# Attention over 8 x 8 windows: heads on even and odd partitions, zero-padded copies of the keys, queries masked on GpSimd

**Trace summary.** The page is one execution under the profiler, slowest core; times in us unless marked ns, Lnnn a source line. Parts: engine busy times, 40 slices in busy tenths (PEclk is TensorE's granted clock), DMA queues, the critical chain, the costliest instruction groups (busy, mean ns, idle before and its releaser), DMA issues. The chain is left out here.

```text
span 3080.4 us, 75296 instructions
## 1 busy us (share of the span) xinstructions
PE 2592.0 (84%) x25687; PEld 1342.1 (44%) x25687; DVE 2351.8 (76%) x4486; ACT 1874.3 (61%) x3692; POOL 930.5 (30%) x880
## 2 busy tenths in 40 slices
PE   1049888888888898888898888885999994999999
PEld 1014444444444444444444444442444451555555
DVE  5748888888888888888888888887999975556551
ACT  4527777777777777777777777774555554334331
POOL 2004444434444444444444444442222223000000
PEclk9989999999999999999999999997999995999999
DMA  6833333333333333333333333337677646333411
GB/s 230 300 101 77 81 80 80 80 80 80 80 80 80 80 80 80 80 80 80 80 78 76 77 79 80 79 80 170 175 178 183 174 119 199 85 126 90 149 43 47
DMA packets 255605, 329.30 MB, mean 107 GB/s; under 512 B 170112, under 2 KB 221952, under 8 KB 254400
## 3 DMA queue, kind: packets, MB, share of 16 engines
q1 hardware_dynamic: 250480, 323.98, 40.7%
q10 hardware_dynamic: 4560, 2.48, 0.4%
q0 software_dynamic: 384, 1.00, 0.1%
HBM read 140.88 MB, written 100.59 MB: 78 GB/s over the span
## 5 line engine op out<-in xcount | busy, mean ns | idle before, releaser
L902 POOL TENSOR_TENSOR p_lo<-p,p_hi 128x512 f16<-128x512 f32 x576 | 673.3, 1169 | 1128.5 <-ACT p_hi L841 1119.7
L960 DVE TENSOR_SCALAR qblk<-q_st,mask 128x384 f16<-128x384 f16 x1164 | 490.2, 481 | 3.1
L968 DVE TENSOR_REDUCE mx<-ps 128x8 f32<-128x512 f32 x582 | 390.9, 685 | 94.3 <-PE ps L690 85.3
L840 ACT ACTIVATE p<-ps 128x512 f32<-128x512 f32 x576 | 342.8, 595 | 159.4 <-PE ps L715 151.9
L709 PE MATMUL ps<-qblk,k_hi 128*64 128x512 f16 x1152 | 233.7, 402 | 149.7 <-DMA qblk<-qblk 124.3
L841 ACT ACTIVATE p_hi<-ps 128x512 f16<-128x512 f32 x576 | 341.1, 592 | 18.1 <-issue 18.1
L633 PE MATMUL ps_l<-slab_lo,wl_hi 128*128 128x384 f16 x882 | 294.3, 334 | 0.0
L634 PE MATMUL ps_l<-slab_hi,wl_lo 128*128 128x384 f16 x882 | 294.2, 334 | 0.0
L632 PE MATMUL ps_l<-slab_hi,wl_hi 128*128 128x384 f16 x882 | 294.2, 334 | 0.0
L1462 PE MATMUL ps_c<-z_hi,w_hi 128*128 128x384 f16 (+1 forms) x864 | 283.2, 328 | 11.6 <-DVE z_lo L1654 11.6
L1464 PE MATMUL ps_c<-z_hi,w_lo 128*128 128x384 f16 (+1 forms) x864 | 282.8, 327 | 0.0
(11 more groups left out here) (182 smaller groups left out, 6382.1 us busy)
## 6 DMA issues: line engine op xcount, KB each, us to landing
qblk<-qblk SPq DMA_DIRECT2D x194, 384.0 KB, 4.7
xb<-in_x SPq DMA_DIRECT2D x4, 4608.0 KB, 15.6
local_d<-loc SPq DMA_DIRECT2D x48, 384.0 KB, 4.2
attn_d<-o_t SPq DMA_DIRECT2D x48, 384.0 KB, 6.1
o_in<-attn_d SPq DMA_DIRECT2D x128, 144.0 KB, 3.7
l_in<-local_d SPq DMA_DIRECT2D x128, 144.0 KB, 3.7
taps<-in_bands SPq DMA_DIRECT2D x32, 576.0 KB, 5.0
dw_d<-d_out SPq DMA_DIRECT2D x32, 576.0 KB, 4.2
```

The costliest lines, as they stand in the source:

```text
L840: act.activation(p32[w % SLOTS][:], ps_2[w % 2][:], ACT.Exp)
L902: pool.tensor_tensor(p_lo[w % SLOTS][:], p32[w % SLOTS][:], p_hi[w % SLOTS][:], ALU.subtract).then_inc(s_plo, 1)
L960: last = dve.tensor_scalar(qblk[s % 2][hh][:, h], src, mask[:, h:h + 1], None, ALU.mult)
L968: dve.tensor_reduce(mx[:, w * HALF:(w + 1) * HALF], ps_1[w % 2][:].rearrange("p (h j) -> p h j", h=HALF), AX.X, ALU.max).then_inc(s_max, 1)
```

**Old kernel.**

| what | before |
|---|---|
| median of 3 runs (lowest, highest) | 3082.02 us (3072.18, 3084.09) |
| the profiled execution: its time, its span | 3082.23 us, 3080.4 us |
| busy over the span: PE, DVE, ACT, POOL | 84%, 76%, 61%, 30% |
| exponentials of a window (L840), whole program | 576, so 96 units |
| low parts of the exponentials (L902) between 1000 and 1400 us | 124 of 1169 ns, so 20.7 units and 19.35 us for one |
| from the start of one value product (L731 to L733, 36 columns) to the next | 0.025 us (1012.51, 1012.54, 1012.56) |
| from one pair of v products (L655, 64 columns, two column tiles) to the next | 0.03 us (1011.20, 1011.25, 1011.28) |
| from one pair of score products (L709 to L715, 512 columns) to the next | 0.21 to 0.22 us (1011.51, 1011.73, 1011.94) |
| from one convolution product (L632 to L634, 384 columns) to the next | 0.16 to 0.17 us (1012.79, 1012.95, 1013.12) |
| eight DMA issues of the key blocks on the SyncE queue | 5.92 us |
| two DMA issues of the query blocks on that queue; issue to landing | 1.17 us; 4.5 us |

**Task.**

```python
qkv = _conv(xp, w_qkv, 0)
qkv = qkv.reshape(B, 3, nh, dh, hh, ws, ww, ws)
qkv = qkv.transpose(1, 0, 4, 6, 2, 5, 7, 3).reshape(3, B * hh * ww, nh, ws * ws, dh)
q, k, v = (qkv[0], qkv[1], qkv[2])
dots = jnp.einsum('wnid,wnjd->wnij', q, k) * scale
...
attn = jax.nn.softmax(dots + bias[None], axis=-1)
out = jnp.einsum('wnij,wnjd->wnid', attn, v)
```

**Patch.** The weights of q and k are ordered so that the two heads of a pair lie on alternate partitions (`woven`). `qblk` now has four places, one for each pair of heads, for both halves at once: four masked copies of 768 columns per unit, all on POOL. What separates the heads of a pair is the key operand: DMAs copy the even and the odd partitions of the keys into tiles whose other rows stay zero (`kz_hi`, `kz_lo`), and each score product is made twice with 256 columns. The high part of q for the row maxima is copied by DMA in place of a second ACT write. The projections of q and k read the window-ordered copies, which POOL makes one unit earlier and in two buffers. Values are weighted per head, with 64 stationary columns and 18 moving ones, two heads in two column tiles, so that both heads come out in the same columns, and the normalisation, the turning of the result and its ACT copy work on 128 partitions.

```diff
 
         mid = top.enter_context(ExitStack())
...
-        q1 = [[tile(mid, f"q1_{s}{i}", [P, UN], F16) for i in range(2)] for s in range(2)]
-        k_lo = [[tile(mid, f"k_lo{s}{i}", [P, UN], F16) for i in range(2)] for s in range(4)]
+        q1 = [tile(mid, f"q1_{s}", [P, 2, UN], F16) for s in range(2)]
+        kz_lo = [[tile(mid, f"kz_lo{s}{g}", [P, 2, UN], F16) for g in range(2)] for s in range(2)]
...
+
+            def woven(dst):
+
+                return dst.rearrange("p (r d q) -> p r q d", r=4, d=DH)
 
...
 
 
             kblk = [tile(ctx, f"kblk{s}", [P, 2, HALF, UW, PIX], F16) for s in range(2)]
-            qblk = [[tile(ctx, f"qblk{s}{i}", [P, HALF, UW, PIX], F16) for i in range(2)] for s in range(2)]
-            qblk2 = [[tile(ctx, f"qblk2{s}{i}", [P, HALF, UW, PIX], F16) for i in range(2)] for s in range(2)]
+            qblk = [tile(ctx, f"qblk{s}", [P, FOUR, 2, UN], F16) for s in range(2)]
+            qblk2 = [[tile(ctx, f"qblk2{s}{g}", [P, FOUR, 2, UN], F16) for g in range(2)] for s in range(2)]
             slab_hi = [tile(ctx, f"slab_hi{i}", [P, WS + 2, WP], F16) for i in range(2)]
             slab_lo = [tile(ctx, f"slab_lo{i}", [P, WS + 2, WP], F16) for i in range(2)]
-            yw_hi = tile(ctx, "yw_hi", [P, UW, PIX], F16)
-            yw_lo = tile(ctx, "yw_lo", [P, UW, PIX], F16)
-            q_st = [[tile(ctx, f"q_st{s}{i}", [P, UN], F16) for i in range(2)] for s in range(2)]
-            k_hi = [tile(ctx, f"k_hi{s}", [P, 2, UN], F16) for s in range(4)]
+            yw_hi = [tile(ctx, f"yw_hi{i}", [P, UW, PIX], F16) for i in range(2)]
+            yw_lo = [tile(ctx, f"yw_lo{i}", [P, UW, PIX], F16) for i in range(2)]
+            q_st = [tile(ctx, f"q_st{s}", [P, 2, UN], F16) for s in range(2)]
+            k_hi = [tile(ctx, f"k_hi{s}", [P, 2, UN], F16) for s in range(2)]
+            k_lo = [tile(ctx, f"k_lo{s}", [PIX, 2, UN], F16) for s in range(2)]
+            kz_hi = [[tile(ctx, f"kz_hi{s}{g}", [P, 2, UN], F16) for g in range(2)] for s in range(2)]
             mx = tile(ctx, "mx", [P, UW * HALF], F32)
             SLOTS = 3
             p32 = [tile(ctx, f"p32_{i}", [P, HALF * PIX], F32) for i in range(SLOTS)]
             p_hi = [tile(ctx, f"p_hi{i}", [P, HALF * PIX], F16) for i in range(SLOTS)]
             p_lo = [tile(ctx, f"p_lo{i}", [P, HALF * PIX], F16) for i in range(SLOTS)]
-            recip = tile(ctx, "recip", [P, 12, 2], F32)
+            recip = tile(ctx, "recip", [P, 24], F32)
             o_n = [tile(ctx, f"o_n{i}", [P, 3, PIX], F32) for i in range(2)]
             o_t = [tile(ctx, f"o_t{i}", [P, WS, W], F32) for i in range(2)]
             loc = [tile(ctx, f"loc{i}", [P, WS, W], F32) for i in range(2)]
...
                 def copy_queries(m, s):
 
-                    sp.wait_ge(s_qblk, 3 * m + 3)
-                    for hh in range(2):
-                        sp.dma_start(qblk2[s % 2][hh][0:PIX].rearrange("p h w i -> p (h w i)"),
-                                     qblk[s % 2][hh][0:PIX].rearrange("p h w i -> p (h w i)")).then_inc(s_qblk2[s % 2], 16)
+                    sp.wait_ge(s_qblk, m + 1)
+                    for g in range(2):
+                        sp.dma_start(qblk2[s % 2][g][0:PIX].rearrange("p h i n -> p (h i n)"),
+                                     qblk[s % 2][0:PIX].rearrange("p h i n -> p (h i n)")).then_inc(s_qblk2[s % 2], 16)
 
                 def block_keys(n, s):
 
                     sp.wait_ge(s_hi, 6 * n + GK + 2)
                     for h in range(HALF):
-                        rows_ = slice(h * DH, (h + 1) * DH)
+                        first = h // 2 * 2 * DH + h % 2
+                        rows_ = slice(first, first + 2 * DH - 1, 2)
                         sp.dma_start(kblk[s % 2][rows_, :, h].rearrange("p i w x -> p i (w x)"),
-                                     k_hi[s % 4][rows_]).then_inc(s_kblk[s % 2], 16)
+                                     k_hi[s % 2][rows_]).then_inc(s_kblk[s % 2], 16)
+
+                def copy_keys(m, s):
+
+
+                    if past(6 * m - 6):
+                        sp.wait_ge(s_p2, 6 * m - 6)
+                    for g in range(2):
+                        sp.dma_start(kz_hi[s % 2][g][g:P:2].rearrange("p i n -> p (i n)"),
+                                     k_hi[s % 2][g:P:2].rearrange("p i n -> p (i n)")).then_inc(s_kz[s % 2], 16)
+                        sp.dma_start(kz_lo[s % 2][g][g:PIX:2].rearrange("p i n -> p (i n)"),
+                                     k_lo[s % 2][g:PIX:2].rearrange("p i n -> p (i n)")).then_inc(s_kz[s % 2], 16)
+
+                def copy_hi_queries(n, s):
+
+                    sp.wait_ge(s_hi, 6 * n + GQ + 2)
+                    sp.dma_start(q1[s % 2][0:PIX].rearrange("p i n -> p (i n)"),
+                                 q_st[s % 2][0:PIX].rearrange("p i n -> p (i n)")).then_inc(s_q1[s % 2], 16)
 
                 def store(dst, b, n0, src, signal):
                     sp.dma_start(dst.rearrange("b c h w -> b c (h w)")[bass.ds(b, 1), :, bass.ds(n0, WS * W)]
                     t = b * (ROWS // 2) + j
                     for s in range(STEP):
...
 
                 def project(n, s, g):
 
-                    i = (s // 2) % 2
                     bank_ = ps_p
+                    if g == 0:
+                        pe.wait_ge(s_yw, 2 * n + 2)
                     if g < GV:
                         tq, hh = (1, g - GK) if g < GQ else (0, g - GQ)
-                        out = bank_[:, 0:UN].rearrange("p (w r c) -> p w r c", w=UW, r=WS)
-                        split3(out, wqk_hi[:, tq, hh].rearrange("p a b -> p (a b)"),
+                        split3(bank_[:, 0:UN], wqk_hi[:, tq, hh].rearrange("p a b -> p (a b)"),
                                wqk_lo[:, tq, hh].rearrange("p a b -> p (a b)"),
-                               windows(slab_hi[i], s), windows(slab_lo[i], s)).then_inc(s_proj, 1)
+                               yw_hi[s % 2][:].rearrange("p w x -> p (w x)"),
+                               yw_lo[s % 2][:].rearrange("p w x -> p (w x)")).then_inc(s_proj, 1)
                     else:
-                        if g == GV:
-                            pe.wait_ge(s_yw, 2 * n + 2)
                         for k in range(3):
-                            h, l = yw_hi[:, 3 * (g - GV) + k], yw_lo[:, 3 * (g - GV) + k]
+                            h, l = yw_hi[s % 2][:, 3 * (g - GV) + k], yw_lo[s % 2][:, 3 * (g - GV) + k]
                             terms = ((h, wv_hi), (h, wv_lo), (l, wv_hi))
                             for i, (stat, mov) in enumerate(terms):
                                 for hh in range(2):
...
                     if w == 0:
                         pe.wait_ge(s_rhsm, u + 1)
                         pe.wait_ge(s_qblk2[s % 2], 32 * (u // 2 + 1))
-                        pe.wait_ge(s_lo, 6 * u + 2)
+                        pe.wait_ge(s_kz[s % 2], 64 * (u // 2 + 1))
                     if past(6 * u + w - 1):
                         pe.wait_ge(s_exp, 6 * u + w - 1)
                     px = slice(w * PIX, (w + 1) * PIX)
-                    k = s % 4
+
+                    def group(hh, g):
+
+                        return ps_2[w % 2][PIX * hh:PIX * hh + PIX, :].rearrange("p (r q i) -> p r q i", r=FOUR, q=2)[:, :, g]
+
                     for hh in range(2):
-                        pe.matmul(ps_2[w % 2][PIX * hh:PIX * hh + PIX, :], k_hi[k][:, hh, px], qblk[s % 2][hh][:, :, w, :],
+                        pe.matmul(ps_2[w % 2][PIX * hh:PIX * hh + PIX, :], pick[:, w, :], shift[s % 2][hh][:],
                                   start=True, stop=False)
-                    for hh in range(2):
-                        pe.matmul(ps_2[w % 2][PIX * hh:PIX * hh + PIX, :], k_lo[k][hh][:, px], qblk2[s % 2][hh][:, :, w, :],
-                                  start=False, stop=False)
-                    for hh in range(2):
-                        mm = pe.matmul(ps_2[w % 2][PIX * hh:PIX * hh + PIX, :], pick[:, w, :], shift[s % 2][hh][:],
-                                       start=False, stop=True)
+                    for g in range(2):
+                        for hh in range(2):
+                            pe.matmul(group(hh, g), kz_hi[s % 2][g][:, hh, px], qblk[s % 2][:, :, hh, px],
+                                      start=False, stop=False)
+                    for g in range(2):
+                        for hh in range(2):
+                            mm = pe.matmul(group(hh, g), kz_lo[s % 2][g][:, hh, px], qblk2[s % 2][g][:, :, hh, px],
+                                           start=False, stop=g == 1)
                     mm.then_inc(s_p2, 1)
 
                 def weigh(u, s, w):
                         if past(2 * u + g - 1):
                             pe.wait_ge(s_norm, 2 * u + g - 1)
                     for pair in range(4):
-                        two = slice(pair * P, (pair + 1) * P)
-                        out = ps_o[g][:, (w % 3) * 4 * VG + pair * VG:(w % 3) * 4 * VG + (pair + 1) * VG]
```

(159 more changed lines are left out.)

27 lines of the change are left out of this document (10 added, 17 removed).

**Predicted.** PE was taken to bound the attention stage (358.6 of 400 us busy); 1.2 + 0.4 + 0.63 - 0.56 = 1.7 us per unit, times 96, saves about 163 us, giving 2915 us, 8 times in 10 between 2820 and 3030 us.

**After the run.** Change in run time: +11.3%.

The changed kernel took 3426.84 us (median of 4 runs, 3420.1 to 3435.49) against 3079.11 us for the kernel before on the same chip: a ratio of 1.113, 95% interval 1.110 to 1.117. It is slower by 348 us. The profiled execution has a span of 3420.6 us, the one before 3080.4 us.

The account below looks back on a forecast made before the run.

Parts of the forecast that it names:

- the size of the copies: Attention stage, POOL: four masked copies of 768 columns, at its 384-column copy's rate of 533 ns, take about 4.3 us per unit.
- GpSimd's load: Attention stage: with the four masked copies, POOL is left near 12 us of a 19.35 us unit.
- the strongest one to the other side: POOL copies take 9 us and more, low parts come late, SyncE queue fills: 0.3 us more per unit, about 3110 us; slower 0.09.
- the wait for the copy of the blocked queries: Attention stage: PE's idle time for the DMA of qblk, 1.2 us per unit, should go with queries blocked early on POOL.
- the products of the projection: q and k projection: 12 products come down from 0.22 to 0.165 us apart with contiguous copies, saving 0.6 us per unit.
- twelve pairs of narrow value products: Value products: 24 narrow ones in pairs at about 0.03 us, where 12 took 0.025 each, add 0.36 us per unit.
- VectorE and ScalarE were relieved: Per unit, masked copies leave DVE (5.1 us) and ACT (2.3 us); halved normalisation and output copies give some 2 us more.
- the sum: Attention stage savings per unit: 1.2 + 0.4 + 0.63 - 0.56 = 1.7 us, times 96, about 163 us.
- TensorE's own work: Attention stage: PE's own columns stay nearly equal, with 0.63 us less and 0.56 us more per unit.
- the smaller score products: Attention stage on PE: smaller score and turning products together add some 0.2 us per unit.
- the waits for VectorE and its bank: Attention stage: PE's waits for the single projection bank and the maxima shrink with DVE and ACT freer, 0.4 us per unit.

**Why the prediction was wrong.**

The prediction was 2915 us, faster by 5%; measured were 3427 us, slower by 11%.

**The main cause is the four masked copies of the queries on GpSimd, each of 2206 ns, placed in its queue ahead of the low parts of the exponentials that TensorE waits for.** Moved to VectorE, with everything else of the change kept, the kernel took 3058 us in place of 3427, and TensorE's wait for the low parts fell from 238 to 0.2 us (between 240 and 2100 us). With the same copies left on GpSimd but spread between the low parts, and the window-ordered copies behind the third, it took 3180 us with 15.8 us of that wait, so 247 of the 369 us go with the order and not with the amount of work.

The step that failed is the size of the copies. The prediction took the rate of GpSimd's copy of 384 columns (533 ns, 1.4 ns a column) and came to 4.3 us for four copies and 12 us of GpSimd's work per unit. Measured are 8.8 us and 16.4 us (1574 us of GpSimd's work in 96 units): a product with a mask value takes 2.87 ns a column, over twice the plain copy. That the size matters shows in the kernel with two copies on GpSimd and two on VectorE: its two took 4.4 us of a unit, as much as the prediction had taken for four, and TensorE waited 1.9 us for the low parts in the whole stretch (3022 us, one run). The Trainium skill, in GPSIMD Engine Reference, section 4.1, "Engine selection", calls elementwise operations with one input roughly line rate on GpSimd. The masked copy has one input tensor, and the runs do not bear this out for it: 2206 ns on GpSimd, 815 ns in the mean on VectorE. The measurement decides.

The second fault was to compare GpSimd's load with the unit and so to see room for it. What counts is when each low part is ready. From the start of the first low part to the end of the third 13 us passed, and TensorE wanted the second one 4.4 us after that start (it got it after 7.1); it idled 282 us in the stage for them. The prediction named this way as the strongest one to the other side, with "over twice the copy's rate", and priced it at 0.3 us per unit over the time before. It was 3.6 us (22.9 less 19.3).

The price was short twice. The wait itself was 2.9 us of a unit (282 us in 96 units). And a wait is paid again in the clock: after 2.7 us without work TensorE ran 6 us at 0.50 of its clock. Over the stage its busy time rose from 1667 us before to 1858 us, at a granted clock of 0.91 in place of 0.99. With the masks on VectorE, and the same products, it was 1718 us at 0.98, so 51 us of the rise stay with the products of the change, and about 140 us go with the lower clock.

What the prediction had right, by the traces: the wait for the copy of the blocked queries went from 124 us to 1.5 us; the products of the projection start 0.16 us apart instead of 0.22, 0.6 us per unit; twelve pairs of narrow value products start 0.031 us apart where twelve wide ones started 0.026 apart, 0.3 us per unit (0.36 had been taken); VectorE and ScalarE were relieved by 6.0 and 3.0 us of a unit. The relief by itself is worth little, since TensorE had waited for VectorE only 61 us in the stage. A small slip is in the sum: its terms give 1.67 us of a unit and 160 us in all, which from 3082 us leads to 2922 and not to 2915.

**Even without the GpSimd delay the change gains almost nothing** (3058 and 3022 us instead of 2915). With the masks on VectorE the stage is about 145 us longer than forecast, and three terms of the sum account for it.

The first was missing altogether, about 64 us: the start of the loop's turns. The change raises TensorE's products in a turn of the loop from 808 to 1264 as the trace counts them (in the program they are 1216; each product that turns the values is recorded twice). TensorE then stands still up to 3 us at each start of a turn (54 us in the changed kernel, 64 us with the masks on VectorE), and one instruction queue carries 314 packets instead of 43.

The second is TensorE's own work, about 58 us. The sum let it fall by 0.07 us of a unit (0.63 less, 0.56 more); it rose by 0.53 us (1718 against 1667 us in 96 units, at a granted clock of 0.98 and 0.99). A part of that is the turning of the values, with twice 12 recorded products of a unit in 0.50 us each time, where twice 3 had taken 0.32 us: 0.36 us of a unit, where the prediction had 0.2 us for this and the smaller score products together.

The third, about 28 us, are the waits for VectorE and its bank. They were to shrink by 0.4 us of a unit, 38 us; they went from 61 to 51 us with the masks there, as TensorE came to wait for the normalised values.

That more and smaller products are enough for the stall was shown in the kernel before: with its score products cut in two and nothing else changed but their order, it became 3.1% slower, with 264 packets and waits of 98 us. The traces also show instructions being loaded again in each turn: that queue has 12 packets in every turn of the changed kernel and 10 in every turn with the scores cut, and in the kernel before none from 400 to 2000 us. That TensorE waits for these packets is argued from the place and not shown: with the scores cut one of them starts in each of the 22 waits, in the changed kernel in 8 of 22. The Trainium skill, in Runtime: NRT & Kernel Launch, "Instruction fetch mechanics", gives TensorE room for 2048 instructions, filled in blocks of 16 KiB, and says that a taken branch whose target is not in the current window waits for a fetch. The packets agree with the size of a block (5.14 MB in 314). By that page, an estimate of two instructions for each recorded product and one for each of the 103 to 108 others puts the turn before at 1719 and the changed one at 2636, on either side of 2048. But the estimate for the kernel before with its scores cut is 1911, and for a kernel with the same 808 products as before (masks on VectorE, value products put back, v projection cut short) it is 1724, and both fetched in each turn, the latter 240 packets in all with 79 us of stall. So that figure does not separate the held bodies from the others, and what does is open.

Not settled is also why a masked copy takes twice the time per column of a plain one on GpSimd. Between 1000 and 1400 us it took 2201 to 2211 ns in the changed kernel, 2206 ns in the mean in the reordered one, and 2211 ns in the mean with two more copies on VectorE, which speaks against a contention with VectorE; other forms of the operation were not tried.

**What to carry to other kernels.**

Before moving work to an engine with free time, find a row of the same operation on that engine, and lay its pieces into the queue in order of time: what stands behind them, and when does the bounding engine want it? A free share of the unit says nothing on this. When one long product is cut into several, count the instructions of the loop body too, and look at the instruction packets inside the loop and at the first instruction of each turn.

**What the runs showed of the hardware.**

- GpSimd: a masked copy of 128x768 float16 took 2206 ns (2.87 ns a column), a plain copy of 128x384 took 533 ns (1.39); the same masked copy took 815 ns on VectorE in the mean, 399 ns at least and 1401 at most. Between 1000 and 1400 us the 12 of VectorE's copies that overlapped no instruction of GpSimd took 399 to 403 ns, and the one of 1401 ns overlapped 1.2 us of GpSimd's work; so it was VectorE's copy, and not GpSimd's, that got longer where both worked.
- TensorE after a wait of 2.7 us: 6 us at a granted clock of 0.50. A wait of 3.0 us in the kernel with masks on VectorE (1063.9 to 1066.9 us) was followed by a clock of 1.00, so not each such wait costs clock.
- The instruction queue q8 carried 12, 10 and 9 packets in every turn of three loops whose first product came late, and none in the loop where it did not.
- Cutting 512-column products in two at equal columns cost 91 us of 3083: TensorE was idle 34 us longer in the stage and busy 53 us longer, at a granted clock of 0.95 in place of 0.99.
- Twelve pairs of 64-column value products in two column tiles took 0.34 us from the first start to the last, twelve single ones of 128 columns 0.29 us: two tiles at once make up for nearly all of the doubled count.
